# Last layer of a four-part network: the kernel product taken before the channel mix instead of after it

### Which function is being tuned?

```python
# x: (64, 32, 512) float32; attention and a grouped convolution give x1
x1 = x + attention(convolution(x))
# a small network on cond_128 gives, for each of the 64 samples,
# a 32x32 channel mix agg_w and a 32-vector agg_b
y = jnp.einsum('boi,bih->boh', agg_w, x1) + agg_b[:, :, None]
# the 64 samples fall into 8 groups of 8; each group has its own rank-32 pair,
# chosen by gate (8 x 16), and all share one more rank-32 pair
base_out = jnp.matmul(y, kernel) + bias            # kernel 512 x 512
A_eff = jnp.einsum('bn,nri->bri', gate, lora_A)
B_eff = jnp.einsum('bn,nor->bor', gate, lora_B)
delta = B_eff (A_eff y) + lora_B_shared (lora_A_shared y)
out = x1 + base_out + delta
```

### What does the change do?

x1 is no longer turned to token-major and back. Kernel and low-rank part are applied to the feature-major x1 (z = x1 K), z is copied to SBUF, and the mix comes last, with z as the stationary operand, so that the result comes out feature-major and is added into `acc` as it lies; the output is stored feature-major and turned on the host. As the mix's bias now comes after the kernel, its part (bias row times column sums of the effective kernel) is added by itself: the column sums are formed once by eight-column products (`sums_of_a`, `sums_of_kernel`), the bias rows are spread by one product for each pair (`spread_condition`), and `correct` adds them. `low_rank` is four plain float32 products in place of twelve split ones, in two column halves of the array. The selector has 64 columns; the factors pass through `b_rows` and 32 small transfers to `factorB`. TensorE's order, and the functions with it:

```diff
             def factor_a(k):
-                dst = (k_bank, t_bank)[k // 2][:, 256 * (k % 2):256 * (k % 2) + 256]
-                for part in range(4):
-                    last = nc.tensor.matmul(dst, loraA[:, part * 512 + k * P:part * 512 + (k + 1) * P],
-                                            gsel[:, part * 256:(part + 1) * 256], start=part == 0, stop=part == 3)
+                for c in range(4):
+                    last = nc.tensor.matmul((k_bank, t_bank)[k // 2][:, 256 * (k % 2) + 64 * c:256 * (k % 2) + 64 * c + 64],
+                                            loraA[:, c * 512 + k * P:c * 512 + (k + 1) * P], gsel, start=True, stop=True)
-            def factor_b(j, part):
-                last = nc.tensor.matmul((s_bank, v_bank)[j][:, :], gsel[:, part * 256 + j * P:part * 256 + (j + 1) * P],
-                                        loraB[:, part * 512:(part + 1) * 512], start=part == 0, stop=part == 3)
+            def factor_b():
+                for c in range(4):
+                    last = nc.tensor.matmul(q_bank[c // 2][64 * (c % 2):64 * (c % 2) + 64, :], gsel,
+                                            loraB[:, c * 512:(c + 1) * 512], start=True, stop=True)
+            def sums_of_a():
+                pe.wait_ge(a_ok, 2)
+                pe.wait_ge(cond_ok, 1)
+                for h in range(2):
+                    for k in range(KT):
+                        nc.tensor.matmul(q_bank[3][:, 8 * h:8 * h + 8], a_rows[:, k * 256 + h * P:k * 256 + (h + 1) * P],
+                                         ones[:, 0:8], start=k == 0, stop=k == KT - 1)
+                for k in range(KT):
+                    last = nc.tensor.matmul(q_bank[3][RANK:2 * RANK, 16:24], sharedA[:, k * RANK:(k + 1) * RANK],
+                                            ones[:, 0:8], start=k == 0, stop=k == KT - 1)
+            def sums_of_kernel():
+                pe.wait_ge(kern_in, 16)
+                pe.wait_ge(u_ok, 2)
+                pe.wait_ge(b_ok, 2)
+                for k in range(KT):
...
+                    for j in range(KT):
+                        nc.tensor.matmul(dst, kern[:, j * 512 + k * P:j * 512 + (k + 1) * P], ones[:, 0:8],
+                                         start=j == 0, stop=False)
+                    for h in range(2):
+                        nc.tensor.matmul(dst, b_rows[:, h * 512 + k * P:h * 512 + (k + 1) * P],
+                                         u_diag[:, 8 * h:8 * h + 8], start=False, stop=False)
+                    last = nc.tensor.matmul(dst, sharedB[:, at], u_shared, start=False, stop=True)
-            def turn_back(i):
...
-            def transpose_y(i):
...
             def low_rank(i):
-                three(q_bank[0][0:2 * RANK, 0:256], ...
+                for kk in range(2):
+                    for half in range(2):
+                        k = 2 * half + kk
+                        last = nc.tensor.matmul(q_bank[2][64 * half:64 * half + 64, 0:256],
+                                                inside[:, k * 512 + i * 64:k * 512 + i * 64 + 64],
+                                                pair(i)[:, k, :], start=kk == 0, stop=kk == 1)
+            def spread_condition(i):
+                used(pe, corrected, KT * i)
+                nc.tensor.matmul(q_bank[3][:, 256 * (i % 2):256 * (i % 2) + 256], ones[64:64 + TILES, :],
+                                 cond_rows[:, i * 256:(i + 1) * 256], start=True, stop=True).then_inc(rows_done, 1)
             def mix(i):
-                    nc.tensor.matmul(q_bank[s][:, :], mixbd[s], turned_tile(2 * i + s),
-                                     start=True, stop=True).then_inc(y_done, 1)
+                used(pe, result, KT * i)
+                pe.wait_ge(bd_ok, 2 * i + 2)
+                pe.wait_ge(z_ok, 2 * i + 2)
+                for k in range(KT):
+                    for s in range(2):
+                        at = 256 * (k % 2) + s * P
+                        last = nc.tensor.matmul(q_bank[k // 2][:, at:at + P], z_sb[2 * (i % 2) + s][:, k * P:(k + 1) * P],
+                                                mixbd[2 * (i % 2) + s], start=True, stop=True)
...
+            factor_a(3)
+            turn_condition()
+            out(last - 1, 10)
+            factor_b()
+            out(last - 1, 11)
+            sums_of_a()
             out(last - 1, 12, 13, 14, 15)
+            sums_of_kernel()
             low_rank(0)
             times_kernel(0, 0)
+            context_of(last)
+            times_kernel(0, 1)
+            spread_condition(0)
+            low_rank_out(0)
             out(last, 0, 1)
...
-            for i in range(2, TILES // 2 - 1):
-                turn_back(i + 1)
-                times_kernel(i, 0)
-                mix(i + 1)
-                times_kernel(i, 1, (0, 1))
-                transpose_y(i + 1)
-                times_kernel(i, 1, (2, 3))
-                low_rank_out(i)
-                low_rank(i + 1)
+            for i in range(3, PAIRS):
+                low_rank(i)
+                times_kernel(i, 0)
+                mix(i - 1)
+                times_kernel(i, 1)
+                spread_condition(i)
+                low_rank_out(i)
+            mix(PAIRS - 1)
```

VectorE's part of a pair is now `low_low`, `x_low`, `finish` and `correct` (the last two four operations each), ScalarE's is two copies of z (`z_copy`), `low_high`, two of `outside_high` and `x_high`:

```diff
+            def correct(i):
...
+                for k in range(KT):
+                    at = pair(i)[:, k, :]
+                    nc.vector.scalar_tensor_tensor(out=at, in0=q_bank[3][:, 256 * (i % 2):256 * (i % 2) + 256],
+                                                   scalar=wsum[:, 8 * k + i:8 * k + i + 1], in1=at,
+                                                   op0=ALU.mult, op1=ALU.add).then_inc(corrected, 1)
             def finish(i):
-                for s in range(2):
-                    nc.vector.tensor_tensor(at, ktn((k_bank, t_bank)[s][:, :]), at, ALU.add).then_inc(result, 1)
+                for k in range(KT):
+                    dve.wait_ge(mixed, KT * i + 2 * (k // 2) + 2)
+                    dve.wait_ge(corrected, KT * i + k + 1)
+                    nc.vector.scalar_tensor_tensor(out=at, in0=q_bank[k // 2][:, 256 * (k % 2):256 * (k % 2) + 256],
+                                                   scalar=bias_col[:, k:k + 1], in1=at,
+                                                   op0=ALU.add, op1=ALU.add).then_inc(result, 1)
```

More of the change, by code:

```diff
@@ L40 @@
 MIX = 8
+PAIRS = TILES // 2
 NLORA, RANK = 16, 32
@@ L123, in build @@
         loraA = wo_land[:, 0:REP * HID]
-        factorA = wo_land[:, 0:REP * HID].rearrange("p (k g r) -> p k g r", k=KT, g=LGROUPS)
         loraB = w32[:, 0:2048]
-        gateT = w32[:, 2048:2080]
+        gate8 = w32[:, 2048:2056]
         sharedA = w32[:, 2080:2208]
-        sharedB = w32[32:64, 2208:2720]
-        bias_row = w32[64:65, 2208:2720]
+        sharedB = w32[RANK:2 * RANK, 2208:2720]
+        bias_col = w32[:, 2720:2724]
+        gsel, ones = small[:, 0:64], small[:, 64:192]
+        wsum = small[:, 192:224]
+        u_diag, u_shared = small[:, 224:240], small[RANK:2 * RANK, 240:248]
         kern = work[:, 0:2048]
-        factorB = work[0:RANK, 0:4096]
-        y_sb = [cos_k, sin_k]
-        mixbd = [work[:, 5120 + 128 * s:5248 + 128 * s] for s in range(2)]
+        factorB = work[0:RANK, 2048:6144]
+        cond_rows = work[64:64 + TILES, 2048:4096]
+        b_rows = work[:, 6144:7168]
+        mixbd = [plain_k[:, P * s:P * (s + 1)] for s in range(4)]
         kern_parts = (hT_hi, hT_lo)
+        inside = wo_land[:, 0:2048]
         outside = [part[:, 0:512] for part in w]
-        inside = [part[:, 512:768] for part in w]
-        low = [part[:, 768:1024] for part in w]
-        yT = [part[:, 1024:2048] for part in w]
+        xT = [[part[:, 2048 + 1024 * s:3072 + 1024 * s] for part in kern_parts] for s in range(2)]
+        low = [part[:, 4096:4352] for part in kern_parts]
+        a_rows = work[:, 5120:6144]
+        z_sb = [work[:, 512 * s:512 * s + 512] for s in range(4)]
         con_in, set_in = sem("con_in"), sem("set_in")
@@ L314, in _ @@
             sp.dma_start(kern.rearrange("p (t n) -> p t n", t=KT), a["kern"]).then_inc(kern_in, 16)
-            for i in range(TILES // 2):
-                sp.wait_ge(result, 2 * i + 2)
-                for s in range(2):
-                    sp.dma_start(out[bass.ds(2 * i + s, 1), :, :].rearrange("t p (k n) -> p k t n", k=KT),
-                                 turned_tile(2 * i + s)).then_inc(stored, 16)
-            sp.wait_ge(stored, 16 * TILES)
+            sp.wait_ge(b_ok, 2)
+            for g in range(LGROUPS):
+                if g == 6:
+                    sp.wait_ge(u_done, 1)
+                    sp.wait_ge(inside_ok, 1 + KT)
+                for c in range(4):
+                    rows = slice(64 * (c % 2) + 8 * g, 64 * (c % 2) + 8 * g + 8)
+                    sp.dma_start(factorB[8 * c:8 * c + 8, 512 * g:512 * g + 512],
+                                 b_rows[rows, 512 * (c // 2):512 * (c // 2) + 512]).then_inc(b_in[g], 16)
+            for i in range(PAIRS - 1):
+                sp.wait_ge(result, KT * (i + 1))
```

(216 more changed lines are left out.)

247 lines of the change are left out of this document (92 added, 155 removed).

### What did one profiled run look like?

The page is one execution under the profiler, slowest core; times in us unless marked ns, Lnnn a source line. Parts: engine busy times, 40 slices in busy tenths (PEclk is TensorE's granted clock), DMA queues, the critical chain, the costliest instruction groups (busy, mean ns, idle before and its releaser), DMA issues.

```text
span 910.0 us, 17868 instructions
## 1 busy us (share of the span) xinstructions
PE 882.4 (97%) x6779; PEld 678.4 (75%) x6779; DVE 642.6 (71%) x971; ACT 668.6 (73%) x1120; POOL 580.6 (64%) x475
## 2 busy tenths in 40 slices
PE   6999799999999999999999999999999999899997
PEld 2445588888888888888888888788888887667776
DVE  1633788888888888888888888887788888545221
ACT  2457688898888888888888888888888886453431
POOL 0305887887778778877887788778877766412210
PEclk9999999999999999999999999999999999999999
DMA  8964232212122121212121212121211113101102
GB/s 314 375 233 128 70 116 72 87 42 71 39 78 58 37 70 49 70 25 82 36 70 25 82 35 71 24 82 37 77 29 25 25 24 115 43 1 47 43 28 69
DMA packets 34054, 68.34 MB, mean 75 GB/s; under 512 B 4865, under 2 KB 14089, under 8 KB 30514
## 3 DMA queue, kind: packets, MB, share of 16 engines
q1 hardware_dynamic: 33970, 67.22, 23.9%
HBM read 46.23 MB, written 4.19 MB: 55 GB/s over the span
## 4 chain that ended last, share of the span: by engine, by line
PE 67%; POOL 20%; issue 5%; ACT 4%; DVE 3%; DMA 1%; SPq 1%; POOLq 0%; ACTq 0%; DVEq 0%
PE bank L1083 14%; PE bank L1084 13%; POOL work L364 10%; POOL work L354 9%; PE bank L1126 8%; PE bank L1127 8%; PE bank L1010 6%; PE bank L1055 4%; PE bank L1150 4%; PE bank L1016 3%; PE bank L1152 3%; ACT work L550 2%; PE bank L1279 2%; PE bank L1137 1%; PE bank L1260 1%
## 5 line engine op out<-in xcount | busy, mean ns | idle before, releaser
L909 DVE SCALAR_TENSOR_TENSOR acc<-bank,wo_scale,acc 128x512 f32<-128x512 f32 x512 | 369.9, 739 | 78.5 <-PE bank L1127 75.7
L541 ACT ACTIVATE bank<-bank,scale 128x512 f32<-128x512 f32 x384 | 237.5, 663 | 41.1 <-PE bank L1084 33.4
L1083 PE MATMUL bank<-hT_hi,w 128*128 128x512 f32 x640 | 259.8, 406 | 4.5 <-ACT bank L557 4.4
L1084 PE MATMUL bank<-hT_lo,w 128*128 128x512 f32 x640 | 250.5, 391 | 0.0
L1126 PE MATMUL bank<-ctx_hi,wo 128*128 128x512 f32 x512 | 203.2, 397 | 2.6 <-DVE acc L909 2.2
L1127 PE MATMUL bank<-ctx_lo,wo 128*128 128x512 f32 x512 | 200.3, 391 | 0.0
L364 POOL TENSOR_TENSOR work<-work,con 128x512 f32<-128x512 f32 x128 | 174.9, 1379 | 9.2 <-DVE work L862 2.1
L1083 PEld LDWEIGHTS bank<-hT_hi,w 128*128 128x128 f32 x640 | 120.3, 188 | 48.8 <-ACT bank L557 13.8
L354 POOL TENSOR_TENSOR work<-work,con 128x512 f32<-128x512 f32 x90 | 116.4, 1293 | 51.0 <-ACT work L550 51.0
L1084 PEld LDWEIGHTS bank<-hT_lo,w 128*128 128x128 f32 x640 | 120.6, 188 | 21.2
L1126 PEld LDWEIGHTS bank<-ctx_hi,wo 128*128 128x128 f32 x512 | 96.3, 188 | 30.6 <-DVE acc L909 6.3
(11 more groups left out here) (112 smaller groups left out, 1232.9 us busy)
## 6 DMA issues: line engine op xcount, KB each, us to landing
acc<-in_x_taps SPq DMA_DIRECT2D x12, 1040.0 KB, 7.7
w<-in_qw SPq DMA_DIRECT2D x48, 256.0 KB, 4.0
work<-plain_k SPq DMA_DIRECT2D x64, 128.0 KB, 2.3
work<-work SPq DMA_DIRECT2D x64, 128.0 KB, 2.3
wo_land<-in_wo SPq DMA_DIRECT2D x8, 1024.0 KB, 5.1
wo_land<-in_x_taps SPq DMA_DIRECT2D x4, 1040.0 KB, 6.7
acc<-in_xT SPq DMA_DIRECT2D x4, 1024.0 KB, 6.6
out_x<-acc SPq DMA_DIRECT2D x16, 256.0 KB, 2.8
```

What stands on the lines that cost most here:

```text
L541: nc.scalar.activation(q_bank[h][:, :], q_bank[h][:, :], ACT.Copy, scale=scale_of(n // BLOCKS, C_Q + h, kt)).then_inc(q_scaled, 1)
L909: nc.vector.scalar_tensor_tensor(out=at, in0=(s_bank, v_bank)[k % 2][:, :], scalar=wo_scale[:, bass.ds(g * PARTS + KT * h + k, 1)], in1=at ...
L1083: nc.tensor.matmul(dst[:, :], at, hi, start=kt == 0, stop=False, skip_group_check=kt > 0)
L1084: return nc.tensor.matmul(dst[:, :], at, lo, start=False, stop=True, skip_group_check=kt > 0)
```

### How long did it take before?

| | before |
|---|---|
| time, median of 3 | 913.0 us |
| the profiled execution's own time, and its span | 911.75 us, 910.0 us |
| TensorE busy | 882.4 us (97%) |
| VectorE, ScalarE, GpSimd busy | 71%, 73%, 64% |
| last scores products end, output of step 30 begins | 771.8 us, 772.25 us |
| first output product of the last step | 809.39 us |
| last six products of TensorE (`low_rank_out`) | start 903.78 us, take 1.52 us |
| 860 to 900 us: TensorE, VectorE, ScalarE, GpSimd busy | 39.6, 11.1, 15.6, 9.4 us |
| a VectorE subtraction bank to SBUF, 128x512 and 128x256 | 692 ns, 417 ns |
| a ScalarE copy bank to SBUF, 128x512 | 600 ns |
| a GpSimd subtraction, 32x512 | 1279 ns |

### What happened to the run time?

New time over old: 0.9963, so close to no change.

The changed kernel takes 908.45 us (median of 20 runs, 906.43 to 914.12), the kernel before 912.7 us (median of 20). The ratio is 0.9963 with a 95% interval of 0.995 to 0.9975: faster, by about 0.4%. The profiled execution took 908.57 us with a span of 906.8 us and a mean granted clock of 0.989; before it was 911.75 us and 910.0 us.

A forecast was written before the change was run, and what follows sets the result against it. Behind the attention TensorE was taken to bound the kernel. Rounds -16, factors -7.5, column sums +9.6, old wait and slow mix -4, new waits +3 and end +1 gave -14, so 899 us, range 891 to 907.

The forecast's parts named there:

- The step that failed: Column sums: forty eight-column products, 80 weight loads at some 0.12 us, 9.6 us; new waits charged 3 us.
- The second step: Each pair's round: 12.1 us falls to 10.1, 2.0 less, or 16 us over eight pairs.
- the two halves of the low-rank product overlap: Low-rank part of a round: four float32 products of 256 columns, halves expected to overlap, 0.9 us.
- full-width records of 128 columns: Basis for the overlap: x8 scores records take 0.24 us, full-width ones would take about four times that.
- The mix: Mix in each round: as many columns as before (1.7 us), but sixteen weight loads instead of four, 1.9 us.
- The spread of the bias: Added product in each pair's round, 0.43 us.
- the factor products: Factors: four times 1.7 and once 7.0 us become 3.8 and 2.6 with 64 columns, 7.5 us less.
- The wait for x1 and the slow mix: Idle 2.3 us and the mix behind it (3.23 us for 1.9) go, about 4 us saved.
- The feared loss through VectorE: Between the last output units VectorE has about 24 us of work in some 28; within the 3 us for waits.
- the end: After the last pair: copy of z and a mix, 2.5 us, less a shorter store; charged 1 us.
- The strongest way to be slower, 920 us,: Small products cost 0.19 us a record, halves do not overlap: sums 5.6, mix 9, low-rank 7 more; slower 0.05.

The follow-up runs named there:

- both: Column sums 128 columns wide instead of 8 and no wait for the condition rows, against the changed kernel: 901.66 us, ratio 0.9878.

### Why was the prediction wrong?

The forecast was 899 us, in a range of 891 to 907; 908.45 us was measured, faster as forecast but by 4.3 us instead of 14.

**The main cause.** What the cheaper rounds and factors gave was paid back in one stretch ahead of the last attention step, by the column sums that the change needs because the bias now comes after the kernel. With 33 of the 40 sum products and the wait ahead of them taken out, the kernel took 894.9 us instead of 908.45 us, so products and wait cost 13.5 us. In the traces of these two kernels the stretch is 13.8 us shorter. Of this about 7.5 us are the products' own time (from the groups at full clock) and 0.7 us is idle time (the 2.2 us wait gone, but 1.5 us in which TensorE now waits for VectorE a little later); the rest, 5.6 us, is the low clock of TensorE in and behind them. The proof of the last part is that the same sums sixteen times as wide, with nothing taken away, made the kernel 3.6 us faster (904.85 us): the granted clock was 0.50 for about 10 us with the eight-column products and 1.00 in the same place with the wide ones. With the wait gone in both, narrow sums gave 905.35 us and 13 us at 0.50, wide ones 901.66 us and a clock of 1.00.

**The step that failed: the sums and the waits priced at full clock.** The forecast charged 9.6 us for 80 weight loads of 0.12 us and 3 us for all new waits, and nothing for the clock. The 9.6 us were well sized: at full clock the first group took 1.86 + 0.34 us and a quarter of the second 1.73 us, 9.1 us in all. But the trace shows 13.6 us at half clock, in two spells, which by 1 minus the clock loses 6.8 us. As time it cost 5.6 us: 0.8 us in the output products behind the wait (3.63 us, against 2.81 us in the kernel with wide sums and no wait), 2.8 us in the last fourteen sum products (6.29 us, against 2 times 1.73) and 1.9 us in the low-rank product and the twelve dense ones behind it (5.86 us, against 3.96 us in that same kernel). The forecast had even read such a slow place in the kernel before, where the mix behind a 2.27 us wait took 3.23 us for 1.9 and the clock was 0.50 for some 3.5 us, and booked it as a saving without naming the clock; it did not ask whether the new order had such a place. It had two: a 2.22 us wait, behind which the clock fell to 0.50 at 792 us, and the eight-column products, in which it fell again at 798.7 us and stayed low until 809 us. The two are not fully apart: with 33 of the 40 products left out and the wait kept, the spell behind the wait lasted 7 us instead of 3, and why it grew is open. As to the idle time, the traces show 0.50 behind 2.22 us of it, and 1.00 from 788 to 800 us, with 1.50 us of it among them, once wait and most of the sums were gone. In the run with wide products the profile counts TensorE as busy for 4.00 of 4 us from 792 to 796 us, at a mean clock of 0.80.

**The second step: 2.0 us saved in each round.** It was 1.38 us (12.1 to 10.72 us), so 11 us over eight pairs instead of 16, and this is nearly as much of the miss as the clock. The mechanism was right: TensorE bounds the round before and after, the two transpose sets are gone, and the two halves of the low-rank product overlap (1.01 us, forecast 0.9, where eight records of L1253 over the full width took 1.54 us). The forecast had put full-width records of 128 columns at about four times the 0.24 us of eight scores records; the trace before has eight of them (L1271) in 0.79 us (862.03 to 862.82 us), 3.3 times that. The mix was even cheaper than the 1.9 us forecast, 1.78 us. What was mis-sized are the seams between groups. The spread of the bias took 0.62 us against 0.43 us; the six products behind the spread took 1.58 us instead of 1.39 us, and each of the two groups of twelve about 2.9 us from start to start, where twelve products at 0.228 us each would take 2.73 us. So each of these places took some 0.2 us more than the forecast's term or the same products before: 0.19 us at the spread and behind it, 0.17 us at the groups of twelve. In the trace the weight load behind the spread starts with its product, at 877.07 us, while inside the group that follows one starts 0.23 us ahead of its product (877.18 for 877.41 us); that this is the extra time is the author's reading, and no run tests it. The forecast's own terms add up to 10.2 us a round, not 10.1, so 1.9 us less and 15 us over eight pairs.

**What held.** From their start to the next group the factor products took 4 times 1.54 and 7.0 us before and take 4 times 0.80 and 1.87 us now, a saving of 8.1 us (forecast 7.5, from 1.7 us where the trace gives 1.54). The wait for x1 and the slow mix are gone, about 4 us (2.27 us idle, 1.7 us of low clock). From the end of the last low-rank output product to the end of the span it was 4.7 us before (905.3 to 910.0 us) and is 6.6 us now (900.2 to 906.8 us), 1.9 us more where the forecast charged 1. But 1.8 us of it are the last mix, which the eight rounds already hold; the forecast counted it twice, and in the sum the end is only 0.1 us longer. The feared loss through VectorE between the last output units did not come: from 817 to 846 us no wait of TensorE of 0.3 us or more is in the trace, and one of 0.9 us for VectorE that the kernel before had there is gone.

**The sum with the measured terms.** Rounds -11, factors -8.1, old wait and slow mix -4.0, sums at full clock +9.1, new wait +2.2, low clock +5.6, end +0.1 and the other waits of TensorE -0.5 (1.7 us before, 1.2 us after) give -6.6 us. The traces show 4.5 us less from the start of step 30's output to the end (137.75 us before, 133.2 us after), the medians 4.3 us. The 2.1 us that are left were not taken apart. Against the forecast of 899 us the two large terms are the low clock, 5.6 us that it had at nothing, and the rounds, 5 us that it had too cheap.

**The strongest way to be slower, 920 us,** was built on small products that pay a full weight load of 0.19 us (188 ns is the mean of one in the trace before, L1083) and on halves that do not overlap. Neither was so: the loads of L1316 last 191 ns each, but sixteen records took 1.86 us, as the next load starts before the last one has ended; a small product took 0.09 to 0.12 us a record at full clock (24 records in 2.20 us, 14 in 1.73 us), and eight records of the two halves 1.01 us. The rival that mattered was the clock, and the forecast had none for it.

### What carries over to other kernels?

Where a change puts a wait or a run of very narrow products ahead of dense work, read the granted clock of the stretch and add what the work takes at half clock, also the work right behind (here 5.6 us against a net gain of 4.3 us). A precomputation done once can eat a saving made eight times, if everything else waits for it: the sums with their wait and low clock came to 16.9 us, the eight rounds saved 11. Where a product takes about as long with 8 columns as with 128 (28 of them took 6.9 and 7.7 us here, all at full clock), it can be tried with more: the kernel with the wide products was the faster one, though it computed the same thing sixteen times.

### What did the runs show of the hardware that was not expected?

- A busy engine at half clock: 28 eight-column products and the twelve dense ones behind them ran partly at 0.50 while TensorE was counted busy for 4.00 of 4 us; with 128 columns the clock was 1.00 in the same place.
- The time goes with the low clock: twenty executions of the changed kernel spread over 7.7 us (mean clock 0.981 to 0.991), four with wide sums and no wait over 1.8 us (900.16 to 901.94 us, clock 0.996 to 0.998). Four show less of a spread than twenty can, and part of the low clock lies between 35 and 105 us, ahead of the sums (3.4 us lost in the profiled execution of both), so how much of the spread the sums bring is not shown.
- VectorE's subtraction of 128x1024 from two SBUF operands took 2.25 us while GpSimd was subtracting on 128 partitions too (783.3 us), 1.22 us at 815.06 us with GpSimd idle and 1.38 to 1.40 us in the rounds; GpSimd's four subtractions took 5.98 us in that stretch and 4.94 us before, where VectorE had mostly nothing to do. That the one slowed the other is the author's reading of these times. If so, it delayed the condition rows, and so the sums, by some 0.9 to 1 us (2.25 less 1.39 or 1.22); that is an estimate, and no run here isolates it.
